# A transformer kernel in fp32: from six stages one after another to attention in 256 slots with the dense work between its score groups

## The chip, the cores and the metric

One core of one Trainium2 chip runs the whole program in one launch. The metric is the time on the device in microseconds, from the first to the last instruction with what lies around them; the number quoted for a kernel is the median of its runs.

## What is computed

Two blocks, each an attention sublayer and a feed-forward sublayer with layer norm ahead and a residual sum behind, on x of 4 batches x 512 tokens x 512 features in float32. The reference, cut:

```
x = x + attention0(layernorm(x))   # qkv with bias, 32 heads of 16, softmax over all keys, ow and ob
x = x + layernorm(x) @ W.T + bias  # W = scales * (codes - 128), dequantized once
x = x + attention1(layernorm(x))   # wq, wk, wv, rotary (one angle per position), causal, wo
h = relu(s0 * (ln(x) @ sign(k0))) * 2
h = relu(ei(h, k1, s1)) * 2        # ei: last fifth of the inputs times -4, signs, scale
x = x + ei(h, k2, s2)
```

Float32 accuracy is kept by splitting operands: a product of two float32 matrices is three matmuls on fp32r parts (high x high, high x low, low x high).

## The kernel before

It has six stages in time, each with all engines in its own block, and two DRAM tensors between them.

pre_phase (layer 0, later layer 1) walks 16 tiles of 128 tokens: layer norm, a transpose of the normalized tile on PE (L397), the three projections with 12 matmuls each (three_pass, L105 to L107), transposes of Q and K (L414), and a split of those into three bf16 parts which SP stores to DRAM (L228). V stays in SBUF.

attention_phase walks 16 groups of eight heads in eight steps each. In a step PE makes, for the next group, the four score tiles of one head (L809, with a mask matmul L812 in layer 1) from which DVE takes row maxima (L738); for this group it makes the four shifted tiles of one key tile (L820), where the maxima enter as three extra rows, ACT takes the exponentials (L786), and PE weights the values one step later (L836, four heads side by side on 32 output columns each, after exponentials of the step before). Contractions of a score are 96 rows: six combinations of bf16 parts times 16. The maxima go through GpSimd (L685 to L694), PE, ACT (L772) and SP (L641) back into rows of q. The four shifted tiles use two banks in layer 0 and three in layer 1. Once per four steps ACT copies the weighted sum out (L776), PE turns it back to token order (L854) and DVE divides by the sums (L744, L749). SP loads rows of q and k (L635), 12 DMAs for four steps and four heads.

post0_phase and post1_phase walk the tiles of a batch again: the attended tile is fetched and transposed, then projection, layer norm and the feed-forward layers. Each product has a bank of its own pair, so that ACT and DVE empty one while PE fills the other.

Order inside an engine is the order in which the code issues; between engines there are only semaphores. A semaphore wait holds everything behind it on that engine, SP's DMA queue included.

## Time and profile before

| | us |
|---|---|
| median of 3 runs | 1398.54 (1398.48 to 1404.53) |
| span of the profiled execution | 1394.1 |
| PE busy | 1301.7 (93%) |
| DVE busy | 935.4 (67%) |
| ACT busy | 771.6 (55%) |
| GpSimd busy | 333.1 (24%) |

Busy time of PE counts overlapping matmuls once, and a matmul is listed with its latency; how fast PE really streams is read from the starts of neighbouring matmuls. A stage's own limit is read from its own stretch, not from the page's shares. In the rows, x12 is a count of instructions, the figure after the bar the mean in ns, and the brackets tell what ended the idle time before.

### The profile page before, as it was taken

The page shows a single profiled execution, that of the slowest core. Times are in us where ns is not written, and L with a number is a line of the kernel's source. Part 1 is how long each engine was busy: PE and PEld are TensorE (multiplying, and loading weights), DVE is VectorE, ACT ScalarE, POOL GpSimd, SP SyncE. Part 2 cuts the span into 40 slices and gives each one's busy share as a digit, 9 for nine tenths or more (in the row PEclk, how much of TensorE's full clock was granted, in tenths as well). Part 3 has the DMA queues.
Part 4 walks back from the last instruction along what each step waited for, and adds up shares of the span by engine and source line. Part 5 has one row for each costly group of instructions (what it writes and reads, how often), then busy time and mean ns, then how long its engine had stood idle before and what let it go on. Part 6 is the DMA issues. An engine that isn't in the chain of part 4 may idle for free. (4 is left out here: it accounts for less than half of the span.)

```text
span 1394.1 us, 27684 instructions
## 1 busy us (share of the span) xinstructions
PE 1301.7 (93%) x7872; PEld 756.3 (54%) x7872; DVE 935.4 (67%) x1716; ACT 771.6 (55%) x1571; POOL 333.1 (24%) x739
## 2 busy tenths in 40 slices
PE   7999879999999999979989999569999999989997
PEld 5888612333333333258868888334555555457885
DVE  6767567788888888447656666546777777555553
ACT  4333317777777777732125555146777777734443
POOL 0000046411111111134330000356444444400000
PEclk9999959999999999999999999789999999999999
DMA  5433382222222222031102233642223223111101
GB/s 192 137 91 85 93 175 78 64 69 69 65 60 61 68 69 69 16 91 46 60 1 63 74 90 91 132 104 67 79 87 87 79 86 89 41 45 55 48 29 51
DMA packets 141926, 106.52 MB, mean 76 GB/s; under 512 B 16176, under 2 KB 133296, under 8 KB 141872
## 3 DMA queue, kind: packets, MB, share of 16 engines
q1 hardware_dynamic: 140592, 101.65, 26.3%
q0 software_dynamic: 1280, 4.20, 0.8%
q8 instruction: 28, 0.46, 0.1%
q14 instruction: 26, 0.21, 0.1%
HBM read 67.25 MB, written 29.36 MB: 69 GB/s over the span
## 5 line engine op out<-in xcount | busy, mean ns | idle before, releaser
L738 DVE TENSOR_REDUCE att_row_max<-att_s 128x2 f32<-128x1024 f32 (+4 forms) x768 | 514.5, 727 | 148.6 <-PE att_s L812 76.9
L786 ACT ACTIVATE att_probs<-att_st 128x512 f32<-128x512 f32 (+3 forms) x1024 | 488.7, 519 | 186.7 <-PE att_st L820 175.2
L820 PE MATMUL att_st<-att_q_rows,att_k_rows 99*128 99x512 bf16 (+3 forms) x1024 | 342.3, 347 | 12.7 <-DMA att_q_rows<-att_max_rows 6.9
L809 PE MATMUL att_s<-att_k_rows,att_q_rows 96*128 96x512 bf16 (+3 forms) x1024 | 304.4, 356 | 26.6 <-DMA att_k_rows<-qk_parts 23.5
L836 PE MATMUL att_o<-att_probs,att_v_group 128*32 128x512 f32 (+3 forms) x2048 | 233.2, 527 | 6.5 <-POOL att_probs L710 4.4
L820 PEld LDWEIGHTS att_st<-att_q_rows,att_k_rows 99*128 99x128 bf16 x1024 | 94.3, 98 | 257.6 <-ACT att_probs L786 199.2
L809 PEld LDWEIGHTS att_s<-att_k_rows,att_q_rows 96*128 96x128 bf16 x1024 | 101.0, 100 | 93.5 <-issue 28.0
L812 PE MATMUL att_s<-att_maskb,att_identb 128*128 128x128 bf16 x512 | 116.0, 227 | 0.0
L674 POOL MEMSET att_v_group<- 128x1024 f32 x4 | 3.7, 952 | 350.5 <-issue 350.5
L685 POOL TENSOR_TENSOR att_max_parts<-att_row_max,att_zeros 128x16 bf16<-128x16 f32 x64 | 14.1, 220 | 291.0 <-DVE att_row_max L738 290.9
L710 POOL TENSOR_SCALAR_AFFINE_SELECT att_probs<-att_probs 128x512 f32<-128x512 f32 x128 | 81.2, 634 | 0.0
L836 PEld LDWEIGHTS att_o<-att_probs,att_v_group 128*32 128x32 f32 x2048 | 40.6, 108 | 74.0 <-issue 61.6
L351 DVE TENSOR_TENSOR pre_parts<-pre_rest,pre_parts 128x512 bf16<-128x512 f32 x64 | 44.3, 692 | 44.6 <-ACT pre_parts L261 44.6
L261 ACT ACTIVATE pre_parts<-pre_rest 128x512 bf16<-128x512 f32 x64 | 40.4, 631 | 58.5 <-DVE pre_rest L348 58.5
L772 ACT ACTIVATE att_max_rows<-att_t 12x512 bf16<-12x512 bf16 x64 | 36.5, 570 | 48.2 <-PE att_t L845 48.2
L812 PEld LDWEIGHTS att_s<-att_maskb,att_identb 128*128 128x128 bf16 x512 | 52.2, 102 | 17.1 <-issue 1.8
L744 DVE RECIPROCAL att_sums<-att_t 128x16 f32<-128x16 f32 x64 | 16.5, 257 | 64.4 <-PE att_t L854 64.4
L707 POOL TENSOR_TENSOR att_gate<-att_zeros 128x1 f32<-128x1 f32 x128 | 24.7, 193 | 145.4 <-ACT att_probs L786 145.0
L105 PE MATMUL pre_q<-qkv_w_hi,pre_xT_hi 128*128 128x512 f32 x128 | 55.2, 431 | 4.1 <-DVE qkv_w_lo L378 2.7
L1382 PE MATMUL post_h<-post_act_hi,post1w_signs 128*128 128x512 f32 x128 | 51.4, 402 | 2.2 <-DVE post_act_lo L930 2.2
L105 PE MATMUL pre_k<-qkv_w_hi,pre_xT_hi 128*128 128x512 f32 x128 | 53.1, 415 | 0.0
L107 PE MATMUL pre_q<-qkv_w_hi,pre_xT_lo 128*128 128x512 f32 x128 | 52.5, 410 | 0.0
(143 smaller groups left out, 2171.6 us busy)
## 6 DMA issues: line engine op xcount, KB each, us to landing
qk_parts<-pre_parts SPq DMA_DIRECT2D x96, 256.0 KB, 2.7
att_q_rows<-qk_parts SPq DMA_DIRECT2D x360, 64.0 KB, 2.3
att_k_rows<-qk_parts SPq DMA_DIRECT2D x360, 64.0 KB, 2.3
main_x<-in_L_attn_x SPq DMA_DIRECT2D x16, 256.0 KB, 2.6
post0w_a_tile<-main_heads SPq DMA_DIRECT2D x16, 256.0 KB, 2.6
post1w_a_tile<-main_heads SPq DMA_DIRECT2D x16, 256.0 KB, 2.7
out<-main_x POOLq DMA_DIRECT2D x16, 256.0 KB, 2.3
...
```

What stands on the lines that cost most here:

```text
L105: pe.matmul(out, lhs_hi, rhs_hi, start=first, stop=False)
L107: return pe.matmul(out, lhs_lo, rhs_hi, start=False, stop=last)
L261: act.activation(parts[:, pair, n, 1, :, at:at + P], rest[:, n, :].rearrange("p (g t) -> p g t", g=KT), ACT.Copy)\
L351: dve.tensor_tensor(parts[:, pair, n, 2, :, at:at + P], piece, parts[:, pair, n, 1, :, at:at + P], ALU.subtract).then_inc(l_done[n], 1)
L710: pool.affine_select(diagonal, diagonal, [[0, QH], [1, P]], ALU.is_ge, 0.0, base=0, channel_multiplier=-1).then_inc(masked, 1)
L738: dve.reduce_max(row_max[:, quad, qt:qt + SPAN, h:h + 1], src, AX_X)\
L786: act.activation(probs[:, s % 2, h, q0:T], st_use(s, h)[0][:, q0:T], ACT.Exp, scale=SCALE)\
L809: mm = pe.matmul(s_bank[qt], q_rows[0:QK_ROWS, buf, h, qt * P:(qt + 1) * P], k_rows[0:QK_ROWS, buf, h, 0:n], start=True, stop=not causal)
L812: mm = pe.matmul(s_bank[qt][:, n - P:n], identb[:, :], maskb[:, :], start=False, stop=True)
L820: mm = pe.matmul(bank[:, q0:T], k_rows[0:MAX_ROWS, buf, h, k * P:(k + 1) * P], q_rows[0:MAX_ROWS, buf, h, q0:T], start=True, stop=True)
L836: mm = pe.matmul(o_bank[32 * h:32 * h + 32, q0:T], v_group[:, par, k, s // QT * QH + h, :], probs[:, s % 2, h, q0:T], start=(k == 0), stop ...
L1382: pe.matmul(h_bank[o % 2][:, :], w, act_hi[:, n, k, :], start=(k == 0), stop=False)
```

## The change

The program is one block instead of six. Its backbone is 256 slots, one for each (layer, batch, group of four heads, key tile): 128 for layer 0, 128 for layer 1. A slot issues on PE: a shifted tile, a pair of score tiles (two heads) for the slot six later, a shifted tile, one dense unit of another batch, a second pair of score tiles, two shifted tiles, and last the weighting of the slot before. Dense units (T transposes of a normalized tile; Q, K, V, O, F products of 12 matmuls; H and Y of 8) are listed by hand in STAGES: 14 run ahead of slot 0, 222 in slots 0 to 255 and 20 behind. Those inside the slots share one bank, d_bank; those outside rotate over four.

Q and K are produced transposed, so that they are no longer turned on PE, and are kept as two fp32r parts in DRAM. A score contracts 48 rows (three combinations times 16); the odd heads lie on partitions 64 and up, the even ones on 0 and up. The maximum is two rows. The mask of layer 1 is two matmuls of 64 rows each. All four shifted tiles use two banks.

The weighted sum is no longer turned: SP stores it and the sums to DRAM, spreads the sums over 128 partitions, DVE takes reciprocals, SP stores them, and later an O unit loads values and reciprocals (nine DMAs) and GpSimd multiplies and splits. The root of the variance is taken by GpSimd with a power, not by ACT. Weights are split piece by piece (512 columns) on GpSimd. Residual tiles go to DRAM between sublayers. SP issues all DMAs.

Core of the diff:

```diff
-Q_BLOCKS = (0, 1, 2, 0, 1, 0)
-K_BLOCKS = (0, 0, 0, 1, 1, 2)
-PARTS = 3
+PARTS = 2
+HALF = 64
+Q_BLOCKS = (0, 0, 1)
+K_BLOCKS = (0, 1, 0)
+Q_ORDER = ((3, 0), (2, 1))
+STEPS = 2 * B * 8 * QT
+QUADS = STEPS // QT
+BATCH = 8 * QT
+LEAD = 6
+FIRST = -14
...
+PRE0 = [("T", 0), ("T", 1), ("T", 2), ("T", 3), ("Q", 0), ("K", 0), ("Q", 1), ("K", 1),
+        ("Q", 2), ("K", 2), ("Q", 3), ("K", 3), ("V", 0), ("V", 1), ("V", 2), ("V", 3)]
...
+PRE1 = [("T", 0), ("T", 1), ("T", 2), ("T", 3), ("Q", 0), ("Q", 1), ("V", 0), ("K", 0), ("K", 1),
+        ("V", 1), ("Q", 2), ("Q", 3), ("V", 2), ("K", 2), ("K", 3), ("V", 3)]
+POST0 = [("O", 0), ("O", 1), ("O", 2), ("T", 0), ("O", 3), ("T", 1), ("F", 0), ("T", 2), ("F", 1),
+         ("T", 3), ("F", 2), ("F", 3)]
+POST1 = ([("O", n) for n in range(4)] + [("T", n) for n in range(4)] + [("H", n) for n in range(8)]
+         + [("Y", n) for n in range(4)])
+
+STAGES = (
+    (START0, 0, 0, 0, FIRST), (PRE0, 0, 1, 0, 2),
+    (PRE0, 0, 2, 0, 32), (POST0, 0, 0, 1, 48),
+    (PRE0, 0, 3, 0, 64), (POST0, 0, 1, 1, 80),
+    (PRE1, 1, 0, 0, 96), (POST0, 0, 2, 1, 112),
+    (PRE1, 1, 1, 0, 128), (POST0, 0, 3, 1, 146),
+    (PRE1, 1, 2, 0, 160), (PRE1, 1, 3, 0, 176),
+    (POST1, 1, 0, 1, 194), (POST1, 1, 1, 1, 214), (POST1, 1, 2, 1, 234),
+    (POST1, 1, 3, 1, STEPS + 5),
...
+def list_units():
+    units, on_bank, turn = [], {}, 0
+    for stage, (plan, layer, b, _, slot) in enumerate(STAGES):
+        for i, (kind, n) in enumerate(plan):
+            alone = not 0 <= slot + i < STEPS
+            bank = turn % SIDE_BANKS if alone else 0
+            turn = turn + 1 if alone else 0
+            units.append(Unit(kind, layer, b, n, slot + i, len(units), bank, on_bank.get(bank, -1), stage))
+            on_bank[bank] = len(units) - 1
+    return units
...
+                def load_attended(u):
+                    m, q = order_of("O", u.idx), quads_until(u.layer, u.b)
+                    sp.wait_ge(vals_out, 64 * q)
+                    sp.wait_ge(recs_out, 16 * q)
+                    wait(sp, at_low, m - 1)
+                    wait(sp, at_ready, m)
+                    if m < 2:
+                        sp.wait_ge(halves_set, 4)
+                    sp.dma_start(tmp[:, 2 + m % 2, :].rearrange("p (g t) -> p g t", g=KT),
+                                 att_dram[u.layer, u.b, :, tok].rearrange("(g p) t -> p g t", p=P)).then_inc(at_in[m % 2], 16)
+                    recs_of = rec_dram[u.layer, u.b, :, tok].rearrange("(g h) t -> h g t", h=8)
+                    for h in range(8):
+                        sp.dma_start(tmp[h * HD:(h + 1) * HD, 4, :].rearrange("p (g t) -> p g t", g=KT),
+                                     recs_of[h:h + 1, :, :].to_broadcast([HD, KT, P])).then_inc(at_in[m % 2], 16)
...
+                def load_rows(v):
+                    layer, b, g, quad, _ = of_step(QT * v)
+                    stage, buf = PLACE[layer, b, 0], v % 3
+                    wait(sp, st_tile, 16 * (v - 2))
+                    for rows, n, blocks in ((q_rows, 0, Q_BLOCKS), (k_rows, 1, K_BLOCKS)):
+                        for i, part in enumerate(blocks):
+                            for odd in range(2):
+                                at = HALF * odd + i * HD
+                                if layer == 0:
+                                    row = g * P + quad * HALF
+                                    src = parts_dram[layer, b, n, part, row:row + HALF, :]
+                                    src = src.rearrange("(u o d) t -> o d u t", o=2, d=HD)[odd]
+                                    sp.dma_start(rows[at:at + HD, buf, :, :].bitcast(F32), src).then_inc(rows_in[buf], 16)
+                                else:
+                                    for e in range(2):
+                                        row = (g // 2 * 2 + e) * P + (g % 2 * 8 + quad * 4) * 8
+                                        src = parts_dram[layer, b, n, part, row:row + 32, :]
+                                        src = src.rearrange("(u o i) t -> o i u t", o=2, i=8)[odd]
+                                        sp.dma_start(rows[at + 8 * e:at + 8 * e + 8, buf, :, :].bitcast(F32), src)\
+                                          .then_inc(rows_in[buf], 16)
...
+                def place_max(v):
+                    sp.wait_ge(max_copied, v + 1)
+                def store_attended(v):
+                    layer, b, g, quad, _ = of_step(QT * v)
+                    sp.wait_ge(o_copied, v + 1)
+                    sp.dma_start(sum_dram[v % 2], o_rows[HD:P:32, :]).then_inc(sums_out, 16)
+                    for h in range(QH):
+                        row = g * P + quad * HALF + h * HD
+                        sp.dma_start(att_dram[layer, b, row:row + HD, :], o_rows[32 * h:32 * h + HD, :])\
+                          .then_inc(vals_out, 16)
+
+                def spread_sums(v):
+                    sp.wait_ge(sums_out, 16 * (v + 1))
+                    wait(sp, recs_done, v - 1)
+                    sp.dma_start(sums[:, v % 2, :], sum_dram[v % 2].rearrange("h (s x) -> (h s) x", x=16)).then_inc(sums_in, 16)
+                def store_recs(v):
+                    layer, b, g, quad, _ = of_step(QT * v)
+                    sp.wait_ge(recs_done, v + 1)
+                    head = g * 8 + quad * QH
+                    sp.dma_start(rec_dram[layer, b, head:head + QH, :].rearrange("h (s x) -> (h s) x", x=16),
+                                 recs[:, v % 2, :]).then_inc(recs_out, 16)
...
+                def slot(s):
+                    if s > 0 and s % QT == 0 and s // QT + 2 < QUADS:
+                        load_rows(s // QT + 2)
+                    if done and done.kind in "QK":
+                        store_parts(done)
+                    if done and done.kind in ("F", "Y"):
+                        store_x(done)
+                    if s > FIRST and ahead and (ahead.kind == "O" or ahead.kind == "T" and not STAGES[ahead.stage][3]):
+                        load_x(ahead)
+                    if s % QT == 0 and 0 < s <= STEPS:
+                        store_attended(s // QT - 1)
+                    if s % QT == 1 and QT < s <= STEPS + 1:
+                        spread_sums(s // QT - 1)
+                    if s % QT == 3 and 2 * QT - 1 <= s <= STEPS + 3:
+                        store_recs(s // QT - 1)
+                    if soon and soon.kind == "O":
+                        load_attended(soon)
+                    if s + 2 in PIECE_AT:
+                        load_piece(PIECE_AT[s + 2])
+                    if s % QT == 2 and 0 <= s + 2 < STEPS:
+                        place_max((s + 2) // QT)
...
+                def attended(u):
+                    m = order_of("O", u.idx)
+                    vals = tmp[:, 2 + m % 2, :]
+                    pool.wait_ge(at_in[m % 2], 16 * 9 * (m // 2 + 1))
+                    step = pool.tensor_tensor(vals, vals, tmp[:, 4, :], ALU.mult)
+                    if u.layer == 0:
+                        step.then_inc(at_step, 1)
+                        pool.wait_ge(at_step, m + 1)
+                        if m == 0:
+                            pool.wait_ge(bias_in, 16 * 6)
+                        vals = vals.rearrange("p (g t) -> p g t", g=KT)
+                        step = pool.tensor_tensor(vals, vals, qkv_bias[:, 2, :].unsqueeze(2).to_broadcast([P, KT, P]), ALU.add)
+                    step.then_inc(at_ready, 1)
...
+                    dve.wait_ge(s_tile, 4 * j + 2 * i + 2)
+                    dve.reduce_max(row_max[:, v % 2, qt, first:first + 2], s_banks[:, 2 * i:2 * i + 2, 0:n], AX_X)\
+                       .then_inc(s_max, 1)
+                    if u.kind == "T":
+                        dve.wait_ge(xT_high, order_of("T", u.idx) + 1)
+                        dve.tensor_tensor(xT_lo[:, :, tok], src[:, :].rearrange("p (k t) -> p k t", k=KT),
+                                          xT_hi[:, :, tok], ALU.subtract).then_inc(bank_free, 1)
...
+                def slot(s):
+                    soon, now, done = AT.get(s + 1), AT.get(s), AT.get(s - 1)
+                    if done:
+                        evacuate(done)
+                    if 0 <= s + LEAD < STEPS:
+                        pair_max(s + LEAD, 0)
+                    if now and now.kind == "T":
+                        normalize(now)
+                    if s % QT == 2 and QT < s <= STEPS + 2:
+                        v = s // QT - 1
+                        dve.wait_ge(sums_in, 16 * (v + 1))
+                        wait(dve, recs_out, 16 * (v - 1))
+                        dve.reciprocal(recs[:, v % 2, :], sums[:, v % 2, :]).then_inc(recs_done, 1)
+                    if 0 <= s + LEAD < STEPS:
+                        pair_max(s + LEAD, 1)
+                    if soon and soon.kind == "T":
+                        statistics(soon)
...
+                def copy_out(v):
+                    act.wait_ge(pv_done, QT * v + QT)
+                    wait(act, vals_out, 64 * v)
+                    wait(act, sums_out, 16 * v)
+                    act.activation(o_rows[:, :], o_bank[:, :], ACT.Copy).then_inc(o_copied, 1)
+
+                def exponentials(i, pair):
+                    for h in (2 * pair, 2 * pair + 1):
+                        act.wait_ge(st_tile, QH * i + h + 1)
+                        if h == 0:
+                            wait(act, pv_done, i - 1)
+                        act.activation(probs[:, i % 2, h, q0:T], st_bank[h % 2][:, q0:T], ACT.Exp, scale=SCALE)\
+                           .then_inc(exp_done, 1)
...
+                def slot(s):
+                    if done:
+                        evacuate(done)
+                    if 0 <= s < STEPS:
+                        exponentials(s, 0)
+                    if s % QT == 0 and 0 < s <= STEPS:
+                        copy_out(s // QT - 1)
+                    if done and done.kind in "QK" and done.layer == 1 and done.n % 2:
+                        turned_high(done)
+                    if 0 <= s < STEPS:
+                        exponentials(s, 1)
+                    if s % QT == 2 and 0 <= s + 2 < STEPS:
+                        copy_max((s + 2) // QT)
+                    if soon and soon.kind == "O":
+                        attended_high(soon)
...
+                def score_pair(j, i):
+                    if j % QT == 0 and i == 0:
+                        pe.wait_ge(rows_in[v % 3], rows_until(v))
+                    wait(pe, s_max, 2 * j + i - 1)
+                    for odd in (1, 0):
+                        at, bank = HALF * odd, 2 * i + odd
+                        mm = pe.matmul(s_banks[:, bank, 0:n], q_rows[at:at + QK_ROWS, v % 3, pair, qt * P:(qt + 1) * P],
+                                       k_rows[at:at + QK_ROWS, v % 3, pair, 0:n], start=True, stop=not layer)
+                        if layer:
+                            for part in range(2):
+                                mm = pe.matmul(s_banks[:, bank, n - P:n], halves[at:at + HALF, part, 0, :],
+                                               halves[at:at + HALF, part, 1, :], start=False, stop=part == 1)
+                        mm.then_inc(s_tile, 1)
...
+                def shifted_tile(i, h):
+                    wait(pe, exp_done, QH * i + h - 1)
+                    pe.matmul(st_bank[h % 2][:, q0:T], k_rows[at:at + MAX_ROWS, v % 3, h // 2, k * P:(k + 1) * P],
+                              q_rows[at:at + MAX_ROWS, v % 3, h // 2, q0:T], start=True, stop=True).then_inc(st_tile, 1)
...
+                def dense(u):
+                    dst, tok, f = dense_bank[u.bank], slice(u.n * P, (u.n + 1) * P), slice(u.n * P, (u.n + 1) * P)
+                    wait(pe, bank_free, u.prior + 1)
...
+                def slot(s):
+                    j, now = s + LEAD, AT.get(s)
+                    if 0 <= s < STEPS:
+                        shifted_tile(s, 0)
+                    if 0 <= j < STEPS:
+                        score_pair(j, 0)
+                    if 0 <= s < STEPS:
+                        shifted_tile(s, 1)
+                    if now:
+                        dense(now)
+                    if 0 <= j < STEPS:
+                        score_pair(j, 1)
+                    if 0 <= s < STEPS:
+                        shifted_tile(s, 2)
+                        shifted_tile(s, 3)
+                    if s % QT == 2 and 0 <= s + 2 < STEPS:
+                        max_transpose((s + 2) // QT)
+                    if 0 < s <= STEPS:
+                        weigh(s - 1)
```

## Rows read from the trace of the kernel before

**Rows 1.** The page: span, then busy us and share of each engine.

```profile
span 1394.1 us, 27684 instructions
...
PE 1301.7 (93%) x7872; PEld 756.3 (54%) x7872; DVE 935.4 (67%) x1716; ACT 771.6 (55%) x1571; POOL 333.1 (24%) x739
```

**Rows 2.** Stretches: us, busy of PE, PEld, DVE, ACT, POOL; clock, DMA share, GB/s.

```profile
172.00:201.00 29.00, 16.69 (x36) 2.59 (x36) 18.50 (x18) 1.87 (x2) 11.02 (x15) 0.50 0.80 140
201.00:595.00 394.00, 389.08 (x2231) 122.23 (x2231) 302.10 (x301) 306.15 (x568) 91.77 (x206) 0.99 0.23 68
...
873.00:905.00 32.00, 17.86 (x92) 9.70 (x90) 17.65 (x41) 5.84 (x9) 11.04 (x15) 0.68 0.68 139
905.00:1228.00 323.00, 300.92 (x2748) 156.91 (x2748) 219.01 (x545) 227.82 (x575) 159.94 (x461) 0.97 0.28 78
```

**Rows 3.** Order of time, PE, layer 0's projections: start us, us, instructions.

```profile
92.44 0.39 PE L107 MATMUL pre_q<-qkv_w_hi,pre_xT_lo 128*128 128x512 f32 x1
92.68 0.39 PE L105 MATMUL pre_q<-qkv_w_hi,pre_xT_hi 128*128 128x512 f32 x1
...
93.38 0.60 PE L397 MATMUL pre_xT<-main_const,pre_xn 128*128 128x128 f32 x4
93.82 0.60 PE L414 MATMUL pre_kT<-main_const,pre_qk 128*128 128x128 f32 x4
```

**Rows 4.** Order of time, all engines, attention of layer 0.

```profile
499.20 2.35 DVE L738 TENSOR_REDUCE att_row_max<-att_s 128x2 f32<-128x1024 f32 x2
...
501.31 0.81 PE L809 MATMUL att_s<-att_k_rows,att_q_rows 96*128 96x512 bf16 x3
...
502.76 1.06 PE L836 MATMUL att_o<-att_probs,att_v_group 128*32 128x512 f32 x8
503.75 0.10 PEld L820 LDWEIGHTS att_st<-att_q_rows,att_k_rows 99*128 99x128 bf16 x1 [0.84 <-ACT att_probs L786]
...
506.75 0.57 ACT L772 ACTIVATE att_max_rows<-att_t 12x512 bf16<-12x512 bf16 x1
...
513.74 2.17 ACT L786 ACTIVATE att_probs<-att_st 128x512 f32<-128x512 f32 x4 [0.67 <-PE att_st L820]
...
519.18 0.57 ACT L772 ACTIVATE att_max_rows<-att_t 12x512 bf16<-12x512 bf16 x1
```

**Rows 5.** Groups by line: busy us, mean ns, idle time before.

```profile
L776 ACT ACTIVATE att_o_rows<-att_o 128x512 f32<-128x512 f32 x64 | 38.0, 593 | 2.6 <-PE att_o L836 2.6
...
L307 DVE BATCH_NORM_STATS2 pre_stats<-main_x 128x6 f32<-128x512 f32 (+1 forms) x32 | 22.0, 686 | 2.6 <-issue 2.6
L319 DVE TENSOR_TENSOR pre_xT_lo<-pre_xT,pre_xT_hi 128x512 fp32r<-128x512 f32 x32 | 21.9, 684 | 8.1 <-ACT pre_xT_hi L243 8.1
...
L503 POOL TENSOR_TENSOR main_x<-main_x,post0w_bias 128x512 f32 (+1 forms) x16 | 20.4, 1277 | 0.0
...
L314 DVE TENSOR_SCALAR pre_xn<-main_x,pre_mean_var,pre_rstd 128x512 f32<-128x512 f32 (+1 forms) x32 | 17.5, 546 | 1.6 <-DVE pre_rstd L311 0.4
...
L309 DVE BATCH_NORM_AGGREGATE pre_mean_var<-pre_stats 128x2 f32<-128x6 f32 x32 | 5.7, 177 | 1.4
```

**Rows 6.** Order of time, SP's queue: start us, us to issue, DMAs.

```profile
200.18 7.63 SPq L478 DMA_DIRECT2D att_scales<-in_L_ffn_q_scales  x16
...
218.96 2.77 SPq L635 DMA_DIRECT2D att_k_rows<-qk_parts  x6
222.28 1.81 SPq L641 DMA_DIRECT2D att_q_rows<-att_max_rows  x3
```

**Rows 7.** The page, DMA issues: count, KB each, median us to landing.

```profile
att_k_rows<-qk_parts SPq DMA_DIRECT2D x360, 64.0 KB, 2.3
```

**Rows 8.** One line, L920: ns of one (min/median/max), first and last start.

```profile
L920 SPq DMA_DIRECT2D post1w_a_tile<-main_heads x14: 615/616/631, 1229.5 to 1328.8; - x14
```

**Rows 9.** Groups by line and form: busy us, mean ns.

```profile
L738 DVE TENSOR_REDUCE att_row_max<-att_s 128x2 f32<-128x1024 f32 x256 | 301.7, 1220 | 71.6 <-PE att_s L809 70.9
...
L738 DVE TENSOR_REDUCE att_row_max<-att_s 128x1 f32<-128x256 f32 x128 | 52.8, 412 | 0.0
```

**Rows 10.** Order of time, the start of the program.

```profile
5.84 1.08 PE L397 MATMUL pre_xT<-main_const,pre_xn 128*128 128x128 f32 x4 [5.84 <-DVE pre_xn L314]
...
17.45 2.50 DVE L378 TENSOR_TENSOR qkv_w_lo<-pre_w_raw,qkv_w_hi 128x512 fp32r<-128x512 f32 x4 [1.50 <-ACT qkv_w_hi L293]
```

1743 lines of the change are left out of this document (587 added, 1156 removed).

## The prediction

> **What bounds the kernel now.** I read the page first, then busy time by stage, then the order of instructions inside a stage. The page gives a span of 1394.1 us with PE busy 93% [rows 1]. The busy share alone would invite the idea that the rest is idle time at the seams; the stages say how much that is. Between them lie stretches where PE is nearly still (172 to 201 and 873 to 905 us, clock down to 0.50 and 0.68) [rows 2], some 60 us, and the short stages lose a little more. Inside a dense stage PE streams: one fp32r matmul of 512 columns starts every 0.233 us, although each is listed at 0.39 [rows 3]. So a unit of 12 such matmuls takes 2.80 us, one of 8 takes 1.86, four transposes about 0.4. In the attention of layer 0 a step of four heads takes 3.11 us (copies of maxima at 506.75 and 519.18 are four steps apart): matmuls on bf16 start 0.215 apart, the eight passes of the weighting hold PE for 1.0, DVE takes its maxima in 2.35, ACT its four exponentials in 2.17 [rows 4]. Three engines are thus close together there, PE ahead. In both kinds of stage several PSUM banks let evacuation run beside the next matmuls.
>
> **What the change takes away.** The seams go (some 60 us, and part of the lower clock). So do the transposes of Q, K and of the attended values. The third bf16 part goes, and a head's contraction falls from 96 rows to 48, so an even and an odd head lie on different halves of the array. If the two run side by side, the eight score matmuls of a slot take 4 x 0.233 = 0.94 us in place of 8 x 0.215 = 1.72; if not, 1.86. No row shows row halves; the nearest is the weighting, whose heads share the array by columns: eight passes in 1.0 us, where one after another at 0.215 they would need 1.72 [rows 4]. I take the sharing. A slot of layer 0 then has 0.94 + 1.0 + 2.80 = 4.74 us of PE work with a dense unit, about 2 without. The Trainium skill, "TensorEngine Tiling (Array Packing)", Key Properties, says that changing the tiling mode drains TensorE. With three changes a slot, each priced by the tail of a matmul (0.39 - 0.215 = 0.17), that would be 5.25 us; this sits under the chain found next, so it moves no term below.
>
> **What the change adds: one bank and one order.** All units in slots 0 to 255 use one dense bank, and DVE frees it only in its next slot, behind the slot's second maximum. That maximum waits for the second score pair, which PE issues after the dense unit. Units cannot overlap their evacuation. From one dense start to the next, in layer 0:
> V, O, F: 2.80 + score pair 0.39 + maximum 1.18 + evacuation 0.69 [rows 4, 5] + 0.15 of handovers = 5.2 us.
> Q, K: ACT must copy first, behind its third and fourth exponential: 2.80 + 0.23 + shifted tile 0.39 + 1.14 + copy 0.59 + DVE 0.69 + 0.2 = 6.05.
> T to T: 0.4 + 0.39 + 1.18 + statistics 0.69 + 0.18 + DVE 0.69 + next slot's first maximum 1.18 + normalization 0.55 [rows 5] + 0.35 = 5.65; T to another unit 3.7; another unit to T 5.2 + 0.95 + 1.75 = 7.9.
> O to O: SP loads the attended tile with nine DMAs, 0.7 [rows 8] + 8 x 0.46 [rows 6] = 4.4 us to issue; the shared reciprocal buffer forbids the next load until GpSimd has multiplied. With 2.3 to land [rows 7] and two GpSimd passes of 1.28 [rows 5] that is 9.4 us (8.1 in layer 1, one pass).
> Once in four slots copy_out waits for the weighting, which now comes last in the slot, and holds back two exponentials: 1.35 us; copy_max another 0.5.
> A slot without a unit: near the old step less what PE sheds, 3.0.
>
> **Layer 0, slots 0 to 127.** A PRE0 stage of 16: 2.8 (entry to T) + 3 x 5.65 + 3.7 + 8 x 6.05 + 4 x 5.2 = 93; three are 278. A POST0 stage of 12: 2 x 9.4 + 4 x 7.9 + 4 x 3.7 + 2 x 5.2 = 76; three are 227. PRE1 of batch 0, where DVE alone takes Q and K with two products (5.9): 91. 26 slots without a unit 78, the two left of the start 12, the copies 32 x 1.85 = 59. Sum 745 us.
>
> **Layer 1, slots 128 to 255: SP.** Rows of q and k are now cut in 24 DMAs per four slots, with 9 more for maxima, sums, values and reciprocals. At 0.46 us each [rows 6] that is 15.2 us of issue per four slots, before any dense work. And they come late: the buffer is free at the last shifted tile of slot s-1 (call it zero), the 24 are issued by 11.0 and landed by 13.4, and slot s+2 begins with the scores that need them. Behind them on SP queue the store of the sums (landed 13.7), their spreading (landed 16.2), and on DVE the reciprocal stands ahead of the second maximum and of the next evacuation. With H units: 16.5 + maximum 0.5 + evacuation 0.7 + H 1.86 + scores and shifted tiles 0.6 gives 20.3 us for four slots. The engines alone would need 4 x 3.8 + 1.5 = 17, as causal tiles are shorter [rows 9]. With Q, K, T, V the engines need 22 and SP's lateness adds 1: 23. With O units the nine-DMA loads fall between the rows: from slot 192's zero, O0's load is issued by 18.4, O0 to O3 then 8 apart, the next rows not before 42.4 and landed at 55.7, so that eight slots take 64 us.
> PRE1 three times, 12 x 23 = 276. Slots 144 to 159 with POST0 100. POST1 of 20 slots 64 + 3 x 21 = 127, three times 381. Two last slots 3. Sum 760 us.
> The floor of this half, all SP issues and no wait, is 605 us (1056 row and slot DMAs, 16 attended loads at 4.4, about 105 others).
>
> **Ends.** Start: the first transposes ran at 5.84 [rows 10]; four T at 2.7 with the weight splits (DVE 2.50 each [rows 10]) between them put Q0 near 19; K0 is stored at 26.5, its rows are in at 37.5; six slots at 3.3: 59 us. End: the last sums travel 8.5 us, then load 4.4 + 2.3, multiply, split 3.2, O0 at 18.5; three more O at 8, four T 14, H and Y with their two waits for the low part 28, store 3: 89 us.
>
> **Sum.** 59 + 745 + 760 + 89 = 1653 us of span. The profiled execution before had 1394.1 against a median of 1398.5, so 4.4 more: 1658 us.
>
> **Where covers fail.** Costed at nothing: GpSimd's piece splits (1.5 + 1.3 us a slot), under the dense unit; if they lag, SP's load_piece waits and holds place_max behind it, and each slot concerned (47) could cost up to 2.8. The causal mask (0.8) lies under the next slot. SP in layer 0 has 21 DMAs, 9.7 us per four slots of 22, and waits, not PE. Bounds: the pair sharing between 0.94 and 1.86 a slot (0 to +0.9 on some 120 slots; PE's own sum passes the chain only in V, O and F slots), a DMA issue between 0.41 and 0.48 (minus or plus 40 us on layer 1), handovers between nothing and double (minus or plus 35).
>
> **Rivals.**
> A, faster: the four queues run far enough apart that no chain closes, and only work counts. PE's sum in layer 0 is 128 x 1.94 + 74 x 2.80 + 28 x 0.4 + 16 = 482; layer 1 is SP's 605; with the ends 1235 of span, 1239 us. For it: ACT and DVE have slack on the sum. Against: one bank, and the position of the maximum ahead of the evacuation, are in program order. It decides if DVE's evacuation starts less than 0.4 us after the dense unit ends. 12%.
> B, slower than forecast: the heads of a pair run one after the other, and each mode change drains. PE then has 5.66 + 0.5 = 6.2 in a slot with V, O or F, 6.4 with Q or K. 40 x 1.0 + 34 x 0.4 in layer 0, about half in layer 1: plus 81, 1739 us. 17%.
> C: SP's lateness is hidden and only the engine chains stand: layer 1 falls to 12 x 22 + 95 + 3 x 105 = 675, 1573 us. 15%.
> D: the chains are half loosened by work I put in series, and the gain of the seams meets the rest at no change: 1398 us. 4%.
> The forecast, 1658, 52%.
> The Trainium skill, "TensorEngine Tiling (Array Packing)", PSUM Bottleneck, warns that tiling speeds up TensorE and not the PSUM evacuation. That is rival A's refutation in a sentence; by it alone B's and the forecast's times stand.
>
> **How the numbers follow.** A measurement tells about 0.5% from no change, 1391.5 to 1405.5. Faster 0.13 (A and a sliver of D), same 0.03, slower 0.84. The range keeps B and C and half of the way from C to D, and leaves out A: 1470 to 1790.
>
> **What would show it.** In the profile after: dense starts 5.2 to 6.1 us apart in slots of layer 0; PE waiting for DVE's evacuation as the largest wait; PE busy falling to about 75%; SP issuing without a break in layer 1, with scores waiting for the DMA into k_rows and the DVE reciprocal waiting for the sums; O units 8 to 9 us apart. Wrong if PE stays over 90% busy with the dense bank freed at once, if q_rows land before slot s+2, or if the two halves of the span do not split near 745 to 760.

## The result and the profile after

| | before | after |
|---|---|---|
| time, median | 1398.5 us (1397.8 to 1404.5) | 1811.6 us (1806.5 to 1817.2) |
| ratio | | 1.2945, 95% interval 1.2908 to 1.2982 |
| span of the profiled execution | 1394.1 us | 1811.0 us |
| mean granted clock of PE | 0.967 | 0.836 |

The direction was the forecast one, the size was not: 1811.6 against 1658, and above the upper end of the range, 1790. The page of the changed kernel, beside [rows 1]:

```profile
span 1811.0 us, 22847 instructions
...
PE 1403.3 (77%) x7744; PEld 799.8 (44%) x7744; DVE 821.4 (45%) x1104; ACT 650.3 (36%) x1357; POOL 484.5 (27%) x766
...
PEclk9979888978799897977878677897966887987968
```

There are 128 PE instructions fewer, yet PE is listed as busy 102 us longer. A matmul is listed longer at a lower clock, so this is a first hint; the forms of the matmuls differ too, so it proves nothing by itself. The stretches up to slot 0, slots 0 to 127, slots 128 to 255, and behind, with the columns of [rows 2]:

```profile
0.00:69.40 69.40, 42.51 (x164) 30.04 (x164) 37.09 (x54) 14.41 (x24) 4.99 (x19) 0.95 0.50 157
69.40:891.90 822.50, 668.66 (x3216) 334.09 (x3216) 420.75 (x490) 344.33 (x649) 185.18 (x236) 0.86 0.30 88
891.90:1723.70 831.80, 644.32 (x4192) 400.95 (x4188) 343.77 (x528) 280.59 (x665) 270.05 (x485) 0.81 0.26 76
1723.70:1811.00 87.30, 47.85 (x178) 34.71 (x178) 19.75 (x33) 11.00 (x19) 24.24 (x26) 0.75 0.16 50
```

The forecast had 59, 745, 760 and 89. So 10, 77 and 72 us are missing in the first three, and the end of the kernel is not the matter. The clock column is where to look: 0.86 and 0.81 where the kernel before had 0.99 and 0.97 in its long stages [rows 2]. Added up over the records, PE was granted 1.2 GHz for 597 us, in 86 stretches, 232 us of them in slots 0 to 127 and 311 us in slots 128 to 255.

The order of time on PE over two T units (L909) shows how it begins and what it costs:

```profile
256.05 1.09 PE L909 MATMUL d<-const,tmp 128*128 128x128 f32 x4 [2.40 <-DVE tmp L645]
257.07 0.80 PE L851 MATMUL s<-k_rows,q_rows 48*128 48x512 f32 x2
257.66 0.63 PE L868 MATMUL st<-q_rows,k_rows 50*128 50x512 f32 x2
258.22 1.91 PE L885 MATMUL o<-probs,v_all 128*17 128x512 f32 x8
...
263.21 1.09 PE L909 MATMUL d<-const,tmp 128*128 128x128 f32 x4 [1.93 <-DVE tmp L645]
```

PE waits 2.40 and 1.93 us for the normalization, and between these waits everything runs at half speed: the weighting takes 1.91 us where it takes 1.05 at full clock (and took 1.06 before [rows 4]). A dense unit that falls into such a stretch is seen here, as the clock recovers. It is an O unit, and its wait, which the profile puts down to nothing ("issue"), ends with the split of its tile on GpSimd (L526, from 1034.87 to 1036.13):

```profile
1036.23 0.57 PE L77 MATMUL d<-w_hi,xT_hi 128*128 128x512 f32 x1 [3.75 <-issue]
...
1037.88 0.63 PE L78 MATMUL d<-w_lo,xT_hi 128*128 128x512 f32 x1
1038.30 0.63 PE L79 MATMUL d<-w_hi,xT_lo 128*128 128x512 f32 x1
...
1040.18 0.39 PE L78 MATMUL d<-w_lo,xT_hi 128*128 128x512 f32 x1
1040.40 0.39 PE L79 MATMUL d<-w_hi,xT_lo 128*128 128x512 f32 x1
```

Starts are 0.43 apart, then 0.23 as in [rows 3]. Of the 192 dense units other than T, 61 had some of their time at 1.2 GHz, 15 of these nearly all of it; from first to last start the 192 take some 110 us more than 0.233 us a matmul would. The Trainium skill, "TensorE: Matmul & The Clock Gate", section "Loop structure matters more than you think", says that copying a finished result out of PSUM doesn't cost PE its clock as long as the next matmuls follow at once, and that a long wait for a DMA ahead of the matmuls does. The trace agrees in direction: the kernel before had PE busy for 389 of 394 us in its attention and a granted clock of 0.99 [rows 2], this one waits ahead of T and O units and has 0.86 and 0.81. The waits here are for VectorE and GpSimd, not for a DMA alone.

A slot in which the clock held, with a K unit, from its first matmul (326.98) to that of the next unit (333.21):

```profile
326.98 0.50 PE L77 MATMUL d<-xT_hi,w_hi 128*128 128x512 f32 x1 [0.57 <-DVE stage_lo L658]
...
329.62 0.39 PE L79 MATMUL d<-xT_hi,w_lo 128*128 128x512 f32 x1
329.94 0.50 PE L851 MATMUL s<-k_rows,q_rows 48*128 48x512 f32 x2
330.27 0.40 PE L868 MATMUL st<-q_rows,k_rows 50*128 50x512 f32 x2
330.60 1.05 PE L885 MATMUL o<-probs,v_all 128*17 128x512 f32 x8
...
333.21 0.50 PE L77 MATMUL d<-w_hi,xT_hi 128*128 128x512 f32 x1 [0.87 <-DVE stage_lo L658]
```

Two score matmuls of a pair (x2) take 0.50 together and the next instruction starts 0.33 after their start: the row halves do run side by side. The slot is 6.23 us long, against 6.05 forecast, and PE waits only 0.87 of it. The waits by engine:

```profile
ACT probs L769 <- PE st L868: 687.8, 335, 9.0
...
DVE row_max L624 <- PE s L855: 410.6, 200, 9.9
...
PEld st L868 <- ACT probs L769: 253.4, 257, 3.2
...
PE d L909 <- DVE tmp L645: 114.8, 58, 7.7
PE d L77 <- issue: 114.0, 26, 16.7
...
PE s L851 <- DMA k_rows<-qk_parts: 15.2, 5, 6.5
...
PE d L77 <- DVE stage_lo L658: 19.9, 25, 0.9
```

ScalarE and VectorE wait for PE, and PE waits little for an evacuation. The 114 us of "issue" ahead of L77 are waits of O units for GpSimd's split of their tile, as at 1036.23: in slots 0 to 255 PE stands 98 us ahead of its 28 O units and 106 us ahead of its 56 T units. The waits ahead of the first O unit of each stage in layer 1 (slots 146, 194, 214 and 234) are 10.4 to 12.0 us each. In slot 194 the rows for the scores come first on SP's queue, then the nine DMAs of the attended tile, and only then GpSimd:

```profile
1328.39 0.80 PE L851 MATMUL s<-k_rows,q_rows 48*128 48x512 f32 x2 [3.82 <-DMA k_rows<-qk_parts]
...
1330.34 3.79 SPq L320 DMA_DIRECT2D tmp<-recs_dram  x8
...
1335.95 1.26 POOL L513 TENSOR_TENSOR tmp<-tmp 128x512 f32<-128x512 f32 x1 [15.00 <-DMA tmp<-recs_dram]
...
1340.18 0.77 PE L77 MATMUL d<-w_hi,xT_hi 128*128 128x512 f32 x1 [10.44 <-issue]
```

For rows that SP loads PE waits 15 us in the whole kernel, in five places, three of them in layer 1 and beside O units (8.4 us). SP's queue in a group of four slots with H units, where the forecast had it issue without a break:

```profile
1392.53 4.05 SPq L345 DMA_DIRECT2D q_rows<-qk_parts  x12
1396.63 4.43 SPq L345 DMA_DIRECT2D k_rows<-qk_parts  x12
...
1404.13 0.36 SPq L368 DMA_DIRECT2D sums<-sums_dram  x1
1412.03 1.32 SPq L352 DMA_DIRECT2D q_rows<-max_rows  x2
```

The 24 DMAs take 8.5 us here (0.35 each, not 0.46), and then SP stands still for 7.5 us of the 25.7 between two placings of maxima.

### The profile page after: what moved, and what is told of

Its sections match the earlier page's. It is cut to its first block, busy times and chain, and to the rows that moved or that the text cites. A ratio compares the mean times of both kernels' runs of the same rounds, so it can differ in the third digit from the quotient of the medians.

```text
span 1811.0 us, 22847 instructions
## 1 busy us (share of the span) xinstructions
PE 1403.3 (77%) x7744; PEld 799.8 (44%) x7744; DVE 821.4 (45%) x1104; ACT 650.3 (36%) x1357; POOL 484.5 (27%) x766
## 4 chain that ended last, share of the span: by engine, by line
PE 57%; issue 12%; DVE 10%; SPq 7%; ACT 6%; DMA 4%; POOL 3%; POOLq 0%; DVEq 0%; ACTq 0%
PE d L77 9%; PE o L885 9%; PE st L868 8%; PE d L78 7%; PE d L79 7%; PE s L851 6%; ACT probs L769 4%; DVE row_max L624 3%; SPq L320 3%; PE d L909 3%; SPq L345 2%; DVE tmp L645 2%; PE s L895 1%; PE s L855 1%; PE d L946 1%
## 5 line engine op out<-in xcount | busy, mean ns | idle before, releaser
L624 DVE TENSOR_REDUCE row_max<-s 128x2 f32<-128x1024 f32 (+3 forms) x512 | 521.1, 1022 | 754.3 <-PE s L855 410.6
L769 ACT ACTIVATE probs<-st 128x512 f32<-128x512 f32 (+3 forms) x1024 | 483.2, 517 | 696.2 <-PE st L868 687.8
L868 PE MATMUL st<-q_rows,k_rows 50*128 50x512 f32 (+3 forms) x1024 | 361.6, 464 | 98.9 <-ACT probs L769 84.4
L868 PEld LDWEIGHTS st<-q_rows,k_rows 50*128 50x128 f32 x1024 | 164.7, 210 | 346.3 <-ACT probs L769 253.4
L851 PE MATMUL s<-k_rows,q_rows 48*128 48x512 f32 (+3 forms) x1024 | 302.8, 469 | 17.8 <-DMA k_rows<-qk_parts 15.2
L885 PE MATMUL o<-probs,v_all 128*17 128x512 f32 (+3 forms) x2048 | 268.8, 601 | 0.7 <-POOL probs L580 0.7
L77 PE MATMUL d<-w_hi,xT_hi 128*128 128x512 f32 x296 | 145.6, 492 | 121.8 <-issue 114.0
L851 PEld LDWEIGHTS s<-k_rows,q_rows 48*128 48x128 f32 x1024 | 135.9, 206 | 100.6 <-issue 77.9
L909 PE MATMUL d<-const,tmp 128*128 128x128 f32 x232 | 48.9, 349 | 114.8 <-DVE tmp L645 114.8
L77 PEld LDWEIGHTS d<-w_hi,xT_hi 128*128 128x128 f32 x296 | 67.8, 229 | 156.7 <-issue 124.6
L78 PE MATMUL d<-w_lo,xT_hi 128*128 128x512 f32 x296 | 135.6, 458 | 0.0
L79 PE MATMUL d<-w_hi,xT_lo 128*128 128x512 f32 x296 | 133.7, 452 | 0.0
L77 PE MATMUL d<-xT_hi,w_hi 128*128 128x512 f32 x240 | 113.0, 471 | 22.1 <-DVE stage_lo L658 17.3
L909 PEld LDWEIGHTS d<-const,tmp 128*128 128x128 f32 x232 | 32.1, 175 | 133.2 <-issue 131.4
```

What stands on the lines that cost most here:

```text
L77: pe.matmul(out, lhs_hi, rhs_hi, start=first, stop=False)
L78: pe.matmul(out, lhs_hi, rhs_lo, start=False, stop=False)
L79: return pe.matmul(out, lhs_lo, rhs_hi, start=False, stop=last)
L624: dve.reduce_max(row_max[:, v % 2, qt, first:first + 2], s_banks[:, 2 * i:2 * i + 2, 0:n], AX_X)\
L769: act.activation(probs[:, i % 2, h, q0:T], st_bank[h % 2][:, q0:T], ACT.Exp, scale=SCALE)\
L851: mm = pe.matmul(s_banks[:, bank, 0:n], q_rows[at:at + QK_ROWS, v % 3, pair, qt * P:(qt + 1) * P], k_rows[at:at + QK_ROWS, v % 3, pair, 0: ...
```

## The experiments

Times are medians; a ratio is that to the kernel before, run on the same chip (1398.6 to 1400.6 us). The brackets behind a ratio are its 95% interval; where it is 0.006 to 0.009 to either side, as in some of these runs, a difference of some 10 us can't be told from nothing.

**1. Fillers ahead of every unit.** Four or eight matmuls on zeros.

```diff
 if now:
+    for _ in range(4):     # 8 in the second
+        pe.matmul(o_bank[:, :], idle_w[:, 0:P], idle_w[:, P:], start=False, stop=False, ...)
     dense(now)
```

> The changed kernel with four more bf16 matmuls of 512 columns (zero weights, added to the output bank, so they change no value) put just ahead of each dense unit of slots 2 to 255, where PE waits for its bank. They cost 4 x 0.215 = 0.86 us of PE time at the high clock, about what PE idles there. Theory 1, the clock: of the 153 us by which the profile after exceeds the forecast span, most is PE work at 1.2 GHz (597 us of the span were granted half clock), so with the gaps filled the clock stays at its higher level, the mean rises from 0.84 to over 0.95 and the time falls by 100 to 150 us, to 1660 to 1710 us. Theory 2, the chains themselves are longer than I summed and the clock is a by-product: added PE work can only lengthen them, 1810 us or more.

Measured 1796.8 us, 1.2844 (1.2783 to 1.2904), 333 us at 1.2 GHz.

> As the run with four, with eight such matmuls (1.72 us at the high clock), more than most waits ahead of a dense unit. Theory 1: the clock is as high or higher, but in slots with V, O or F units the filling outlasts the wait by up to 1 us; 1670 to 1730 us. Theory 2: 1850 us or more.

Measured 1897.4 us, 1.3558 (1.3486 to 1.3629), 264 us at 1.2 GHz. The clock is bought back, but in slots with Q, K or V PE has only some 0.9 us to spare, so there the fillers themselves are late work. Neither theory is decided by this: cause and price are mixed.

**2. The second score pair ahead of the unit.**

```diff
-    dense(now)
-    score_pair(j, 1)
+    score_pair(j, 1)
+    dense(now)
```

> The changed kernel with one thing undone: PE issues the second score pair ahead of the dense unit, not behind it. The second maximum then runs under the dense unit and DVE's evacuation follows it at once. Chain theory (one bank and the maximum between unit and evacuation set the slot): V, O and F slots lose 0.4 us until PE's own work binds, the way to and between T units loses up to 1.2 us, Q and K of layer 0 lose only 0.2 since ACT's exponentials stand ahead; together 60 to 110 us less, 1700 to 1750 us, more if the clock recovers too. Rival (PE's sum with mode changes sets the slot): within 1% of 1811 us.

Measured 1751.6 us, 1.2496 (1.2454 to 1.2537): 60 us less, as the chain through the second maximum has it. The time at 1.2 GHz stays at 554 us. Of the orders that were undone here, this one is the dearest.

**3. Half the row DMAs in layer 1** (12 for four slots, as in layer 0; the rows loaded are not the right ones, so the output differs).

```diff
-    if layer == 0:            # and the count of DMAs that is waited for
+    if True:
         row = g * P + quad * HALF
```

> The changed kernel with the rows of q and k of layer 1 loaded by 12 DMAs per four slots as in layer 0, not 24, so that layer 1's attention takes rows of other features (its values are another computation of the same shape; nothing else changes). SP theory (24 issues of 0.46 us make the rows and the sums late): quads of H units go from 20.3 towards 17 us, those of PRE1 lose 1 us, those with O units some 5 us, layer 1 loses 60 to 90 us in all, 1720 to 1750 us. Rival (SP's lateness is hidden, the engines set layer 1 too): no change beyond 0.5%.

Measured 1802.9 us, 1.2859 (1.2798 to 1.2920), 9 us less, which the intervals don't quite tell from nothing. PE's waits for rows in layer 1 fall from 8.4 to 1.4 us. So SP's lateness exists only beside O units; as a term of every group of four slots, as the forecast had it, it is not there.

**4. Evacuation in the unit's own slot**, between the maxima and between the exponentials.

```diff
-    if done: evacuate(done)          # DVE and ScalarE, head of slot
     pair_max(s + LEAD, 0)
+    if now: evacuate(now)
     pair_max(s + LEAD, 1)
```

> Against the changed kernel (1811.6 us): the evacuation of a slot's unit is issued in the same slot, on DVE between the first and the second maximum and on ScalarE between the first and the second pair of exponentials. My forecast held that PE waits above all for the evacuation, which stands behind the second maximum. Theory 1 (that chain sets the pace): in the 96 or so slots of Q, K, V, F and T the maximum of 1.18 us comes off the chain, at least 0.7 us each in 150 slots, and the time falls by 100 to 150 us to 1660 to 1710. Theory 2 (PE's own serial row of instructions is nearly as long as the chain: in the trace of the changed kernel the direct waits of PE for an evacuation of the dense bank come to only about 100 us, while it is busy for 1403 of 1811 us): at most half of these 100 us is gained and moved exponentials cost some of it back, 1750 to 1800 us. I hold 2 for the likelier.

Measured 1796.9 us, 1.2841 (1.2816 to 1.2865). In layer 0 a K slot goes from 6.23 to 5.28 us, which is most of the maximum's 1.18, and the three stages of 16 from 110, 111 and 107 us to 100, 99 and 99. But the last three stages rise from 397 to 405 us in sum, as by the order of the code two of ScalarE's exponentials now stand behind the H unit (an H slot at full clock goes from 4.7 to 5.3 us). The first fourteen slots without a unit rise from 54.0 to 58.5 us, but they vary without a cause in the edit too (56.2 in run 9). In a K slot nothing is left but PE's own row:

```profile
481.14 0.50 PE L77 MATMUL d<-xT_hi,w_hi 128*128 128x512 f32 x1
...
484.08 0.50 PE L852 MATMUL s<-k_rows,q_rows 48*128 48x512 f32 x2
484.42 0.40 PE L869 MATMUL st<-q_rows,k_rows 50*128 50x512 f32 x2
484.75 1.05 PE L886 MATMUL o<-probs,v_all 128*17 128x512 f32 x8
485.73 0.49 PE L869 MATMUL st<-q_rows,k_rows 50*128 50x512 f32 x1
...
486.07 0.41 PE L869 MATMUL st<-q_rows,k_rows 50*128 50x512 f32 x1
486.41 0.51 PE L77 MATMUL d<-xT_hi,w_hi 128*128 128x512 f32 x1
```

5.27 us without a wait: 2.94 for the unit, 0.34 + 0.33 + 0.98 behind it, 0.68 ahead of the next. The forecast's sum of PE work, 4.74, had no mode changes; with its price for three of them it was 5.25. The Trainium skill, "TensorEngine Tiling (Array Packing)", Key Properties, says that a change of the tiling mode drains TensorE. The size fits, and sits 0.8 us under the chain of the change, but the cause is not shown: behind another kind of matmul the first pair holds PE for 0.33, where later pairs of the changed kernel start 0.23 apart,

```profile
199.75 0.39 PE L868 MATMUL st<-q_rows,k_rows 50*128 50x512 f32 x1
199.98 0.40 PE L851 MATMUL s<-k_rows,q_rows 48*128 48x512 f32 x2
```

and the first pair's weight load begins only with the pair itself (329.94), so that a drain and a late load can't be told apart here.

**5. Both: scores first and evacuation in the own slot.**

> Scores first (the second score pair ahead of the dense unit, which alone gave 1751.6 us) together with the evacuation in the same slot: DVE takes both maxima and then evacuates, ScalarE evacuates between the two pairs of exponentials. DVE's second maximum then lies under the dense unit and nothing stands between the unit's end and its evacuation. Theory 1 (chains): the best of both, Q, K, V slots at 5.0 to 5.4 us, 1640 to 1700 us. Theory 2 (PE's serial row at the clock it is given): PE needs 0.95 + 1.0 + 0.9 + 2.8 and its mode changes in a slot anyway, 1720 to 1760 us, no more than 30 us below scores first alone.

Measured 1767.5 us, 1.2630 (1.2589 to 1.2671): 16 us worse than scores first alone. The last three stages explain it, 387 us there and 406 here; the other stages gain a few us. Moving an evacuation helps Q and K, hardly V (5.43 to 5.28 us in run 4), and costs in the stages with H.

**6. Weighting no longer last.**

```diff
+    weigh(s - 1)
     dense(now)
     score_pair(j, 1)
     ...
-    weigh(s - 1)
```

> One part of the change undone: the weighting of the slot before is issued ahead of the dense unit, no longer last in the slot. PE's work is the same, so by PE's serial row alone nothing changes (1800 to 1820 us). Theory: the copy of the attended values (once in four slots, 64 in all) no longer waits for a weighting behind the dense unit; in the changed kernel slots that begin a group of four are 1.5 us longer than odd ones (7.72 against 6.23 us for Q and K in layer 0). If that comes off, minus 64 x 1.0 to 1.5, 1715 to 1750 us. Rival: the weighting has to wait for the third and fourth exponential of the slot before (and in layer 1 for GpSimd's mask behind them), and now the dense unit waits with it; that is over 1 us in each slot with Q or K, and the time goes up to 1850 to 1950 us. I hold the rival for the likelier, as the cover that the dense unit gave to the exponentials is gone.

Measured 1793.7 us, 1.2829 (1.2776 to 1.2882): in sum neither the gain nor the loss that was expected. In layer 0 the Q and K slots that begin a group of four do fall, from 7.7 to 6.3 us, the slots without a unit become more even, 3.2 to 4.2 us in place of 3.1 to 5.5, and T to T falls from 7.3 to 6.2; the other Q and K slots stay, and V and the stages of layer 1 get a little slower. But the time at 1.2 GHz fell as well, to 465 us, so this run alone doesn't say which of the two gained (run 12 does).

**7. Fillers ahead of T and O units only**, eight at each of 84 places. The edit is that of run 1 with `now.kind in "TO"`.

> Eight matmuls on zeros (512 columns, bf16, adding nothing to the bank of attended values) are issued ahead of the T and O units of slots 2 to 255 alone, 84 places, where PE waits longest (for normalization or for GpSimd's product). Clock theory: PE's low clock (1.2 GHz for 597 us of the changed kernel) begins in the gaps of T and O units and goes on into the Q, K, V and F units behind them; the fillers take 1.7 us out of gaps of 2 to 6 us and so cost nothing at full clock, the time at low clock falls to 300 us or less, and the time by 40 to 80 us, to 1730 to 1770 us. Rival (the low clock is a mere companion of the waits, which would be there at either clock): time at low clock falls but the total stays within 10 us of 1811. Third: the fillers run at the low clock themselves, 3.4 us each time, and add 84 x 1 us, 1890 us.

Measured 1739.4 us, 1.2435 (1.2397 to 1.2473): 72 us less, by work that computes nothing. The time at 1.2 GHz is halved, 289 us. The same place as above:

```profile
254.20 1.90 PE L974 MATMUL o<-idle_w 128*128 128x512 bf16 x8
256.78 0.63 PE L912 MATMUL d<-const,tmp 128*128 128x128 f32 x4 [0.68 <-DVE tmp L648]
...
260.42 1.90 PE L974 MATMUL o<-idle_w 128*128 128x512 bf16 x8
262.57 0.63 PE L912 MATMUL d<-const,tmp 128*128 128x128 f32 x4 [0.25 <-DVE tmp L648]
```

The fillers lie in PE's wait, the transposes take 0.63 and not 1.09, and T follows T after 5.79, where the forecast had 5.65 and the changed kernel 7.16. Slots 0 to 127 and 128 to 255:

```profile
70.20:860.00 789.80, 686.85 (x3536) 346.03 (x3536) 418.49 (x491) 342.13 (x649) 185.35 (x236) 0.95 0.31 92
860.00:1648.80 788.80, 669.34 (x4543) 398.38 (x4539) 342.23 (x527) 277.93 (x665) 270.04 (x485) 0.91 0.28 81
```

**8. The control: the same fillers, narrow.**

```diff
-    pe.matmul(o_bank[:, :], idle_w[:, 0:P], idle_w[:, P:], ...)
+    pe.matmul(o_bank[:, 0:32], idle_w[:, 0:P], idle_w[:, P:P + 32], ...)
```

> The control for the fillers ahead of T and O units (1739.4 us): the same eight instructions at the same 84 places, with 32 columns each in place of 512, so that TensorE is hardly busier than in the changed kernel (1811.6 us) while order, waits and instruction count are those of the fillers. Clock theory: no gain, 1800 to 1825 us, with about 600 us at 1.2 GHz again. Rival (the fillers help by where they stand, for instance by spacing the units from the waits before them): 1735 to 1760 us with the time at 1.2 GHz unchanged.

Measured 1806.5 us, 1.2939 (1.2877 to 1.3002), 565 us at 1.2 GHz: no gain. The order, the semaphore waits and the number of instructions are those of run 7, only most of the work in the fillers is gone:

```profile
254.07 0.40 PE L974 MATMUL o<-idle_w 128*128 128x32 bf16 x8
256.24 1.09 PE L912 MATMUL d<-const,tmp 128*128 128x128 f32 x4 [1.77 <-DVE tmp L648]
```

So the 72 us are the clock's, and this is the run that shows it.

**9. Attended tiles by 2 DMAs**, with the reciprocals laid out in DRAM by token block.

```diff
-    for h in range(8):
-        sp.dma_start(tmp[h * HD:(h + 1) * HD, 4, :]..., recs_of[h:h + 1, :, :].to_broadcast(...))
+    sp.dma_start(tmp[:, 4, :], rec_dram[layer, b, :, n, :].unsqueeze(1).to_broadcast([8, HD, KT * P]))
```

> Against the changed kernel (1811.6 us): the reciprocals lie in DRAM so that those of one tile of 128 tokens are in one piece for each of the eight heads of a group, and the attended tile is loaded by 2 DMAs in place of 9. The output is the same. My forecast put the O units at 9.4 us (layer 0) and 8.1 us (layer 1) because of these nine issues (4.4 us of SP). Theory (the issue of the nine is on the chain): 7 x 0.46 = 3.2 us come off each of the 16 gaps from O to O that are not covered, and off part of the other O units, 24 x 3.2 = 77 us at most, minus 40 to 77 us, 1735 to 1770 us. Rival (the GpSimd passes and the shared buffer of reciprocals set the pace, or the new DMA, which reads each row sixteen times, lands later than the eight small ones did): less than 20 us, 1790 to 1812 us.

Measured 1799.6 us, 1.2846 (1.2759 to 1.2932): 12 us, the rival's side, and no more than the interval is wide. O to O falls only from 10.8 to 9.6 us in layer 0. The changed kernel's row for an O unit shows what stands behind the load:

```profile
348.68 1.29 POOL L513 TENSOR_TENSOR tmp<-tmp 128x512 f32<-128x512 f32 x1 [1.77 <-DMA tmp<-recs_dram]
350.04 1.04 POOL L520 TENSOR_TENSOR tmp<-tmp,qkv_bias 128x512 f32<-128x512 f32 x1
...
358.38 1.26 POOL L526 TENSOR_TENSOR xT_lo<-tmp,xT_hi 128x512 fp32r<-128x512 f32 x1 [6.05 <-ACT xT_hi L801]
```

GpSimd has the product with its bias by 351 and later waits 6.05 us for ScalarE's high copy, which stands last in ScalarE's slot, behind exponentials that wait for the dense unit. Loading sooner doesn't move that. An earlier place for this copy was not tried, so its price is argued only. Nor did it take away the long waits of layer 1: ahead of the first O unit, in slots 146, 214 and 234, PE still waits 11 us.

**10. Scores first with the fillers of run 7.**

> Scores first (alone 1751.6 us, 60 less) and eight matmuls on zeros ahead of T and O units (alone 1739.4 us, 72 less) together. If the two causes are separate (the order within a slot and the clock) they add up: 1670 to 1695 us, with the time at 1.2 GHz at 290 us or less. If scores first gained by the clock as well, or fillers gained by standing where the scores would now stand, the sum is less: 1710 to 1735 us. I expect the first, nearer to its upper end.

Measured 1706.5 us, 1.2184 (1.2153 to 1.2215). Against 1811.6 that is 105 us of the 132 that the two gave alone: mostly separate causes, with an overlap of 27. The scores now take some of the wait that the fillers took, which is the likely reason; no run separates it.

**11. Four and five together.** Scores first, fillers, 2 DMAs, evacuation in the own slot for Q, K, V, F; then also the weighting ahead in slots with T, O or no unit and in each fourth slot.

> A version that is meant to be faster: scores first, fillers ahead of T and O units, attended tiles loaded by 2 DMAs, and the evacuation of Q, K, V and F units in their own slot (T, O, H and Y as in the changed kernel, since the H and Y stages lost 4 us each when theirs were moved). Output the same. If terms add: 1811 - 60 - 72 - 50 - 20 = 1610 us, range 1580 to 1660. If the second core rival holds (PE's serial row is the floor in most slots by then) 1660 to 1700. In no case is the kernel before (1398.5 us) reached: PE's own serial row of 5.27 us in 74 slots of layer 0 and the T and O chains stay.

Measured 1653.9 us, 1.1828 (1.1796 to 1.1859), 226 us at 1.2 GHz: 158 us below the change, PE busy 85%. The evacuation of Q, K, V and F now starts 0.04 us after the unit's end. It is the best version found, and still 253 us above the kernel before.

> The same four with a fifth: the weighting of the slot before goes ahead of the unit in slots without a unit, with a T or O unit, and in each fourth slot, and stays last in the others. Where it stood ahead of the unit in all slots, slots without a unit fell from 3.9 to 3.4 us and T to T from 7.3 to 6.2, while Q, K and V gained nothing and the whole fell by 18 us. Theory: the gain is in these places only, so picking them gives more than all of them: 30 to 45 us below the four. Rival: the fillers have already taken what the earlier weighting gives in T and O slots (both fill the same wait of PE), leaving the slots without a unit and the fourth slots: 10 to 25 us below the four.

Measured 1657.0 us, 1.1840 (1.1810 to 1.1870): nothing, less than either theory had. Layer 1's stages of 16 fall (90 and 91 to 86 and 86 us), layer 0's rise (95.9 to 98.4). That a Q behind the early weighting waits for the exponentials of the slot before would explain the rise; it was not tested.

**12. Early weighting where the clock is held** (runs 6 and 7 together).

> Fillers ahead of T and O units (alone 1739.4 us) and the weighting of the slot before ahead of the unit in every slot (alone 1793.7 us, 18 less than the changed kernel, with 132 us less at 1.2 GHz). If the earlier weighting gains by its own waits (copies of the attended values, slots without a unit), it adds its 18 us or more: 1705 to 1725 us. If it gained by the clock alone, that gain is already taken and its price in Q, K and V slots is left: 1740 to 1765 us. I hold the second for the likelier, since the excess of the dense units by the low clock fell by 41 us in that run and the time by only 18.

Measured 1765.3 us, 1.2604 (1.2583 to 1.2625): 26 us more than the fillers alone, although the time at 1.2 GHz is less still (227 us). T to T stays (5.81 us in the mean, now 5.67), but Q and K in layer 1 rise from 5.9 to 6.5 us and V from 6.8 to 7.1. So where the clock is held, the early weighting costs time in Q, K and V slots. That leaves the clock for the 18 us of run 6, and "weighting last" is worth its place.

## Why the prediction was right or wrong

**The direction and the mechanism.** Right that the change trades seams of some 60 us for chains in the slots: one dense bank, with the evacuation behind it ahead of the next unit. A Q or K slot of layer 0 takes 6.9 us in the mean, or 6.5 at full clock; the kernel before needs 3.11 for a step and 2.80 for a unit, 5.9 in all. A slot without a unit takes 4.0 us against 3.11. PE's share fell to 77%, with 75% forecast; that it is so near is partly luck, as matmuls at 1.2 GHz are listed longer.

**The step that failed: the sum was made at full clock throughout.** The forecast counted on getting back "part of the lower clock" with the seams, and took 2.80 for each unit, 1.0 for each weighting. It had itself found waits of some us in every T and O slot, and the rows of the seams [rows 2] showed a clock of 0.50 and 0.68 where PE does little. No term priced it. Measured: 597 us at 1.2 GHz; 72 us come back by filling T and O waits alone, and none with the narrow control. The remaining 289 us at 1.2 GHz were not removed, so the whole term is likely more than 72; how much more was not measured.

**The rest of the miss.** The span is 158 us over the forecast's 1653. Run 7 takes back 74; the 84 that are left in it lie mostly in places that can be named, with the copies of the forecast spread over its stages:

| | forecast | run 7 |
|---|---|---|
| start | 59 | 70 |
| three stages of 16, layer 0 | 300 | 312 |
| three stages of 12, layer 0 | 244 | 253 |
| slots 96 to 111 | 98 | 106 |
| 26 slots without a unit, layer 0 | 90 | 104 |
| slots 144 to 159 | 100 | 117 |
| slots 192, 193, 254 and 255 | 3 | 13 |

The last row is a slip of the sum: from slot 192 on it priced 3 x 20 + 2 of the 64 slots. The three last stages of 20 take 381 us in run 7, which is the forecast's figure, but it had them bound by SP, which they are not: luck.

**The chains, slot by slot, were near where the clock held:**

| from start to start | forecast | after, full clock | after, low clock for a part or all |
|---|---|---|---|
| V, layer 0 | 5.2 | 5.43 | 6.97 |
| Q, K, layer 0 | 6.05 | 6.23 | 7.8 to 9.0 |
| T to T, layer 0 | 5.65 | 5.8 (run 7) | 6.7 to 8.7 |
| T to another, layer 0 | 3.7 | 3.68 | 3.7 to 5.5 |
| O to O, layer 0 | 9.4 | 9.95 (run 7, two of six with some low clock) | 10.8 |
| H, layer 1 | 3.8 | 4.05 | 5.94 |

These are medians or ranges; V, Q, K and H are those of odd slots, in which no copy of sums or maxima falls, as in the forecast's own terms. The forecast was short by 0.1 to 0.3 us in most. With the clock largely held (run 7) the three stages of 16 in layer 1 take 94, 93 and 92 us, and the forecast had 92 for each; without the fillers they take 99 to 102.

**Layer 1, SP: wrong in its reason.** The forecast had 23 us for four slots, one of them SP's lateness: away from O units the rows come in time, SP has 7.5 us to spare in 26, and half the DMAs gain 9 us. Its price was too high (0.46 for each issue, 0.35 for these 24). Where it was nearly right is the passing of O loads and rows on one queue: PE waits 3.0, 3.8 and 1.6 us for rows there, and VectorE stands some 10.5 us for the sums beside the first O unit of each of the last three stages. That the stages of 16 still come out at the forecast's 92 us in run 7 is two errors that cancel, SP's microsecond against engine rows that were a little short. The rival with hidden SP was nearly right on SP, and its time, 1573 us, failed on the same missing clock and on stages of 20 that it put at 105 us (144, 126 and 127 in the changed kernel, 118 to 140 in run 7).

**O units: too low, and for another reason.** Issuing two DMAs in place of nine is worth 12 us at most (run 9); the rows show ScalarE's position as what GpSimd waits for, which no run moved.

**Copies and slots without a unit.** 3.0 plus 1.85 for each four slots would be 3.46 a slot; the 26 slots without a unit in layer 0 took 4.03 each, 15 us more in sum.

**The start** was 10 us later: K's first parts left at 32.0 and not 26.5, and the way from there to slot 0 took the rest.

**The pair sharing: right.** The rival in which heads run one after the other is refuted by x2 in 0.50 us. The first pair holds PE for 0.33 and not for the 0.233 of the sum, though. The rival's price, 1739 us, was nearer to the result than the forecast, which says nothing for its mechanism.

**The faster rival** failed where it was said to be decided: in slots with a maximum the evacuation never starts within 0.8 us of the unit's end. With that brought to 0.04 us for Q, K, V and F (run 11) the time is still 1654 us, so the late evacuation is not most of the way to its 1239. PE's serial row of 5.27 us and the T and O chains are the likely rest; nothing was run on them.

**The named sign "PE waits above all for the evacuation" was wrong.** PE's longest waits are for normalization (115 us) and for GpSimd's split ahead of O units (the 114 us of "issue"), and on the weight-loading side for exponentials (253 us). Where an engine works through one row in program order, a chain shows as a little waiting before several instructions.
